# Reciprocals of the maxima as a power on GpSimd, all gate products on VectorE, and two down tiles turned ahead of q2

## The chip, the cores and the metric

The kernel runs on all 8 cores of one Trainium2 chip, each core on 128 of the 1,024 tokens. No core talks to another; every core reads all weights itself. The metric is the device time of the slowest core in microseconds, the median of several executions. All times below are microseconds unless marked ns. The engines are TensorE (PE; its weight loads PEld), VectorE (DVE), ScalarE (ACT), GpSimd (POOL) and SyncE (SP), which here only issues DMAs.

## What is computed

The inputs are x (2 x 512 x 1024), a context (2 x 1024 x 1024), quantization scales, and fp32 weights Wg and Wu (2752 x 1024) and Wd (1024 x 2752). All matrix products are on quantized values:

```python
x = x + matmul(fake_quant(layernorm(x)), fake_quant(ctx))        # uint8 grids
y = layernorm(x); y = y * rsqrt(mean(y*y) + EPS) * rmsnorm_weight
q, s = quant_act(y)                      # s = max|row| / 127, q = round(y / s)
Wq, ws = quant_w(W)                      # the same for each row of Wg, Wu and Wd
gate = (q @ Wgq.T) * s * wsg.T
up   = (q @ Wuq.T) * s * wsu.T
h = silu(gate) * up
q2, s2 = quant_act(h)
x = x + (q2 @ Wdq.T) * s2 * wsd.T
```

So each row of each weight matrix needs its largest magnitude, the reciprocal of it, a rounding to int8, and a turn (transpose) before TensorE can use it.

## The kernel before

The work of a core is a pipeline over weight tiles of 128 rows, written out by hand for each engine with semaphores.

**Gate and up weights.** 22 tiles i (IT = 22, the last of 64 rows), each with 128 rows of Wg and of Wu side by side (2048 floats, 1 MB). SyncE loads them into six slots in turn (`load_w`; four of them in the buffer w_slots, two in the space of wdT, so both names stand for a slot); the load of tile i waits until tile i - 6 is rounded. VectorE takes both maxima of a row (`weights(i)`, L489) and their reciprocals (L492, semaphore w_coef). GpSimd rounds the tile to int8 in two instructions (`round_w`, L288, buffer w_int). TensorE turns it, two int8 taken as one f16 (L669, into one of three PSUM buffers tp), and ScalarE copies it out as bf16 (`empty_w`, L335, w_words).

**Chunks.** Four tiles make a chunk c of 512 columns; there are NCH = 6, the last of 192. For each chunk TensorE multiplies q with the gate and then the up weights (`project`, L738), between the turns of the next chunk's tiles; even chunks go to the PSUM tile gu, odd ones to y_acc. The maxima of the weight rows are turned into a row too (L697) and read by ScalarE (L362, `read_gate_rows`, `read_up_rows`, buffer w_rows). The gate is multiplied by this row. For chunks 0 to 2 (POOL_GATES = 3) ScalarE first copies it out of PSUM (`copy_gate`, L357) and GpSimd multiplies (L295); for chunks 3 to 5 VectorE multiplies out of PSUM (L502). All of these signal gate_lin. Then ScalarE does the silu (L378), GpSimd the product with the up weights' row (`weigh_silu`, L301, silu_made), VectorE the hidden product with up (`hidden`, L510, h_made) and its maximum (L515). `project(c)` for the gate waits until chunk c - 2's gate has left PSUM, and for up until chunk c - 2's hidden product is made.

**Down weights.** Eight tiles j of w_down (128 x 2752, 1.4 MB), called d tiles here. They are loaded into w_words behind the weights, tile j when the chunks whose turned weights lie there are used up (up_mm); the last (LAST = 7) comes in four pieces. VectorE takes the maximum (`d_max`, L580), a clamp as a reduction with a preset column (`d_clamp`, L585) and the reciprocal (`d_invert`, L589, d_coef). GpSimd rounds in two parts of 1536 and 1216 columns (`round_d`, L308; the int8 lies in the space of w_slots, so the rows say w_slots), TensorE turns them, ScalarE copies them out (`empty_d`, L335, wdT). Of tile 7 VectorE rounds and copies one part.

**q2.** When h is complete VectorE makes its scale (`hidden_scale`, L593 to L595) and rounds part 0 (L598), ScalarE part 1 (L439). TensorE turns both (`turn_q2`), ScalarE copies them (q2T). Then `down(j)` multiplies with turned tile j (L755, 22 matmuls).

The order at the end is set by Q2_AFTER, the last d tile that is turned ahead of q2: here 0. Behind q2 TensorE does `turn_d(1)`, then for j = 2 to 6 `down(j - 2)` and `turn_d(j)`, then `down(5)`, the rows of d tiles 4 to 6 (`fill_d_rows(1)`), `turn_d(7)`, `down(6)`, `down(7)`. The results are scaled and added on VectorE in three groups (`finish`, L607, L610) and stored.

Of the kernel before, what the change touches and what calls it, by code (L numbers as in the profile page):

```python
# [837 lines left out]
```

## Time and profile before

| | |
|---|---|
| median of 3 runs | 145.91 us (145.1 to 146.9) |
| the profiled execution | 146.24 us |
| its span on the slowest core | 143.7 us (core 6; the cores lie between 140.2 and 143.7) |
| busy on core 6's page | PE 79.8, DVE 106.8, ACT 96.4, POOL 90.9 us |
| read from HBM by a core | 38.5 MB |
| mean DMA rate over the span | 273 GB/s |

The span is from the first to the last instruction of a core; the rest of the time lies around it. A row of the timeline gives the start in us from the span's start, the busy time of the row, the engine, the line, the operation, what it writes and reads, and how many instructions are merged (x2); in brackets the idle time of the engine ahead of it and what ended it. Instructions of an engine overlap a little in these records, so a start can lie before the end of the row above.

### The profile page before, as it was taken

The numbers are of one execution on the slowest core, as the hardware profiler recorded it, in microseconds if no ns is written. First come the engines' busy times: TensorE is split into PE (matmuls) and PEld (weight loads), VectorE is DVE, ScalarE is ACT, GpSimd is POOL, SyncE is SP. The second block draws the span as 40 slices with busy tenths as digits, with TensorE's granted clock in tenths as the row PEclk, the third lists the DMA queues.
The fourth block names the chain that finished last, engine by engine and source line by source line (L and its number), as shares of the span: only waits on it lengthen the run. The fifth ranks groups of instructions, "written<-read, shape, count | busy, mean of one in ns | idle before, by whom it ended". The sixth has DMA issues, their size and how long they took to land.

```text
span 143.5 us, 2250 instructions; the slowest of 8 cores (140.2 to 143.7 us)
## 1 busy us (share of the span) xinstructions
PE 79.8 (56%) x655; PEld 51.9 (36%) x655; DVE 106.8 (74%) x130; ACT 96.4 (67%) x87; POOL 90.9 (63%) x90
## 2 busy tenths in 40 slices
PE   1301476574840169945675576559833057888571
PEld 1200222222320046523342342335433047787571
DVE  1058343342698999999998797599999799999592
ACT  4204958476859625899788788769427259799850
POOL 3000478394960189569999999975594866888500
PEclk9999997768685555999999999999965555999998
DMA  4799999999999999999999999999999999700012
GB/s 20 191 303 340 338 297 340 322 363 333 338 343 340 345 322 251 308 322 297 299 327 317 327 322 260 259 408 308 322 319 312 347 335 318 270 8 5 2 73 75
DMA packets 5995, 39.20 MB, mean 273 GB/s; under 512 B 800, under 2 KB 1056, under 8 KB 1824
## 3 DMA queue, kind: packets, MB, share of 16 engines
q1 hardware_dynamic: 5984, 39.07, 85.0%
q8 instruction: 5, 0.08, 0.2%
q14 instruction: 6, 0.05, 0.1%
HBM read 38.54 MB, written 0.52 MB: 272 GB/s over the span
## 4 chain that ended last, share of the span: by engine, by line
DMA 27%; PE 17%; DVE 17%; issue 12%; POOL 11%; ACT 9%; SPq 4%; DVEq 1%; POOLq 0%; ACTq 0%
DMA w_words<-ctx 19%; POOL w_int L288 9%; DMA w_slots<-w_gate_up 8%; ACT wdT L335 6%; PE tp L669 5%; DVE w_amax L489 5%; PE y_acc L755 4%; PE gu L738 3%; DVE d_part L580 2%; SPq L235 2%; DVE x_t L546 1%; DVE h L510 1%; DVE wdT L651 1%; DVE w_slots L598 1%; PE row_ps L697 1%
## 5 line engine op out<-in xcount | busy, mean ns | idle before, releaser
L489 DVE TENSOR_REDUCE w_amax<-w_slots 128x2 f32<-128x2050 f32 (+1 forms) x16 | 36.6, 2288 | 13.7 <-DMA w_slots<-w_gate_up 13.4
L335 ACT ACTIVATE w_words<-tp 128x2048 bf16<-128x2048 int8 (+1 forms) x22 | 40.4, 1835 | 8.8 <-PE tp L669 8.5
L288 POOL TENSOR_SCALAR w_int<-w_slots,w_inv 128x1024 int8<-128x1024 f32 (+1 forms) x32 | 35.4, 1119 | 2.0 <-DVE w_inv L492 1.6
L308 POOL TENSOR_SCALAR w_slots<-w_words,d_inv 128x1216 int8<-128x1216 f32 (+1 forms) x15 | 22.3, 1500 | 8.8 <-DVE d_inv L589 5.6
L669 PE MATMUL tp<-ident,w_int 128*128 128x128 f16 (+1 forms) x176 | 17.7, 235 | 17.7 <-POOL w_int L288 17.6
L669 PEld LDWEIGHTS tp<-ident,w_int 128*128 128x128 f16 (+1 forms) x176 | 12.4, 106 | 29.0 <-issue 28.4
L580 DVE TENSOR_REDUCE d_part<-w_words 128x1 f32<-128x2752 f32 x7 | 21.1, 3014 | 0.0
L335 ACT ACTIVATE wdT<-tp 128x1536 bf16<-128x1536 int8 (+2 forms) x15 | 18.6, 1349 | 3.1 <-PE tp L669 3.1
L280 POOL TENSOR_SCALAR wdT<-wdT 128x1024 bf16<-128x1024 uint8 x8 | 8.3, 1043 | 19.5 <-ACT wdT L349 19.2
L288 POOL TENSOR_SCALAR w_int<-wdT,w_inv 128x1024 int8<-128x1024 f32 x12 | 13.3, 1120 | 8.0 <-DVE w_inv L492 8.0
L489 DVE TENSOR_REDUCE w_amax<-wdT 128x2 f32<-128x2050 f32 x6 | 13.7, 2289 | 3.9 <-DMA wdT<-w_gate_up 3.9
L349 ACT ACTIVATE wdT<-w_words,prm,cst 128x1024 uint8<-128x1024 f32 x8 | 9.6, 1233 | 7.3 <-DMA w_words<-ctx 7.3
L669 PE MATMUL tp<-ident,w_slots 128*128 128x128 f16 (+1 forms) x99 | 9.1, 250 | 8.3 <-DVE w_slots L598 7.0
L738 PE MATMUL gu<-w_words,qT 128*128 128x512 bf16 x48 | 13.0, 408 | 0.0
L362 ACT ACTIVATE w_rows<-row_ps 128x512 f32<-128x512 f32 (+3 forms) x15 | 8.1, 540 | 6.4 <-PE row_ps L697 4.0
L738 PE MATMUL y_acc<-w_words,qT 128*128 128x512 bf16 (+1 forms) x48 | 10.5, 354 | 2.9 <-DVE h L510 2.9
L755 PE MATMUL y_acc<-wdT,q2T 128*128 128x128 bf16 (+1 forms) x154 | 10.9, 232 | 1.6 <-ACT wdT L335 1.1
L717 PE MATMUL gu<-wdT,ones 128*128 128x512 bf16 x16 | 7.2, 543 | 7.1 <-POOL wdT L280 7.0
L669 PEld LDWEIGHTS tp<-ident,w_slots 128*128 128x128 f16 (+1 forms) x99 | 7.8, 117 | 9.0 <-issue 8.9
L755 PEld LDWEIGHTS y_acc<-wdT,q2T 128*128 128x128 bf16 (+1 forms) x154 | 9.8, 104 | 2.2 <-issue 2.2
L669 PE MATMUL tp<-ident,wdT 128*128 128x128 f16 x8 | 1.2, 299 | 14.8 <-ACT wdT L388 8.7
L697 PE MATMUL row_ps<-ident,w_amax 128*128 128x128 f32 (+1 forms) x44 | 8.1, 304 | 1.2 <-ACT w_rows L362 1.0
(98 smaller groups left out, 109.6 us busy)
## 6 DMA issues: line engine op xcount, KB each, us to landing
w_slots<-w_gate_up SPq DMA_DIRECT2D x15, 1024.0 KB, 12.2
w_words<-w_down SPq DMA_DIRECT2D x7, 1376.0 KB, 18.7
wdT<-w_gate_up SPq DMA_DIRECT2D x6, 1024.0 KB, 10.7
w_words<-ctx SPq DMA_DIRECT2D x4, 1024.0 KB, 19.0
w_words<-w_down SPq DMA_DIRECT2D x4, 344.0 KB, 16.9
x_t<-x SPq DMA_DIRECT2D x1, 512.0 KB, 6.4
w_slots<-w_gate_up SPq DMA_DIRECT2D x1, 512.0 KB, 11.0
out<-yw SPq DMA_DIRECT2D x1, 256.0 KB, 2.0
```

Of the source, the lines that this page charges most:

```text
L280: pool.tensor_scalar(ctx_q[:, k, :], ctx_int[:, k % CI, :], -CENTRE, 1.0, ALU.add, ALU.mult)\
L288: pool.tensor_scalar(w_int[0:rows(i), i % WQ, n * D:(n + 1) * D], w_floats(i)[:, n * D:(n + 1) * D], w_inv[0:rows(i), i, n:n + 1], Q_MAX7, ...
L308: pool.tensor_scalar(d_int[:, j % 2, part_cols(g)], d_stage[j][:, part_cols(g)], d_inv[:, j:j + 1], Q_MAX7, ALU.mult, ALU.mult).then_inc(d ...
L335: nc.scalar.activation(dst, turned(n, blocks, width, dt), ACT.Copy, bias=bias).then_inc(tp_emptied, 1)
L349: nc.scalar.activation(ctx_int[:, k % CI, :], ctx_pair[k // 2][:, k % 2 * D:(k % 2 + 1) * D], ACT.Identity, bias=prm[:, 3:4], scale=cst[:, ...
L362: nc.scalar.activation(dst, row_ps[:, 0:dst.shape[1]], ACT.Copy, scale=1.0 / Q_MAX7).then_inc(row_read, 1)
L489: nc.vector.tensor_reduce(w_amax[0:rows(i), i, :], with_pads, AX_X, ALU.max, apply_absolute_value=True).then_inc(w_maxed, 1)
L580: nc.vector.tensor_reduce(d_part[:, j, 0:1], d_stage[j], AX_X, ALU.max, apply_absolute_value=True).then_inc(d_maxed, 1)
L669: last = nc.tensor.transpose(tp[0:cols, n % TPS, b * P:b * P + part], words[:, at:at + cols], ident16[0:part, 0:part])
L697: last = nc.tensor.transpose(row_ps[:, b * P:b * P + part], column.to_broadcast([part, P]), ident32[0:part, 0:part])
L738: ins = nc.tensor.matmul(gate_up[c][:, n, 0:cols], qT[:, k, :], wT[c][:, n, k, :], start=(k == 0), stop=(k == KD - 1))
L755: last = nc.tensor.matmul(y, q2T[0:pair_rows(k), k, :], wdT[0:pair_rows(k), k, j * P:(j + 1) * P], start=(k == 0), stop=(k == 2 * IB - 1))
```

## The change

Five things are changed at once:

- The reciprocals of the weight maxima move from VectorE to GpSimd, at the head of `round_w`: a tensor_tensor of 128 x 2 with the operation power against a tile that holds -1. GpSimd waits for its own result.
- The clamps and reciprocals of the maxima of d tiles 0 to 6 move to GpSimd too, at the head of `round_d(j, 0)`: a tensor_scalar with a maximum, then the power, each awaited. Tile 7 keeps both on VectorE.
- All gate products are on VectorE, out of PSUM. ScalarE's three copies and GpSimd's three products are gone. VectorE does `gate(c)` behind tile 4c + 9 and `hidden(c)` behind tile 4c + 13.
- In VectorE's tail the gate of chunk 4 moves ahead of the second down maximum, and the silu of chunk 5 on ScalarE ahead of its down copies.
- Q2_AFTER is 1, so two d tiles are turned and copied ahead of q2. Behind q2 TensorE turns tile j first and then does the down products of DOWNS = (1, 1, 1, 1, 2).

The diff, cut to its core:

```diff
+        less_one = sb("less_one", [P, 2], F32)
...
-        Q2_AFTER = 0
+        Q2_AFTER = 1
...
+        DOWNS = (1,1,1,1,2)
...
             def round_w(i):
+                pool.wait_ge(w_maxed, i + 1)
+                pool.tensor_tensor(w_inv[0:rows(i), i, :], w_amax[0:rows(i), i, :], less_one[0:rows(i), :], ALU.pow)\
+                    .then_inc(w_coef, 1)
                 pool.wait_ge(w_coef, i + 1)
...
-            def gate(c):
-                cols = chunk_cols(c)
-                pool.wait_ge(gate_copied, c + 1)
-                pool.wait_ge(row_read, row_no["w", c, 0] + 1)
-                pool.tensor_tensor(g_buf[:, c % 2, 0:cols], g_buf[:, c % 2, 0:cols], w_rows[:, c % 2, 0, 0:cols], ALU.mult)\
-                    .then_inc(gate_lin, 1)
...
             def round_d(j, g):
-                pool.wait_ge(d_coef, j + 1)
+                if j < LAST and g == 0:
+                    pool.wait_ge(d_maxed, j + 1)
+                    pool.tensor_scalar(d_amax[:, j:j + 1], d_part[:, j, 0:1], SCALE_MIN * Q_MAX7, None, ALU.max)\
+                        .then_inc(d_clamped, 1)
+                    pool.wait_ge(d_clamped, j + 1)
+                    pool.tensor_tensor(d_inv[:, j:j + 1], d_amax[:, j:j + 1], less_one[:, 0:1], ALU.pow).then_inc(d_coef, 1)
+                pool.wait_ge(*((d_coef, j + 1) if j < LAST else (d_last_coef, 1)))
...
-                dve.wait_ge(w_maxed, i + 1)
-                nc.vector.reciprocal(w_inv[0:rows(i), i, :], w_amax[0:rows(i), i, :]).then_inc(w_coef, 1)
...
-            turn_d(Q2_AFTER + 1)
-            for j in range(Q2_AFTER + 2, LAST):
-                down(j - Q2_AFTER - 2)
+            done = 0
+            for j in range(Q2_AFTER + 1, LAST):
                 turn_d(j)
+                ahead = DOWNS[j - Q2_AFTER - 1]
+                for k in range(done, done + ahead):
+                    down(k)
+                done += ahead
                 if j == LAST - 2:
                     fill_d_rows(0)
-            down(LAST - 2)
             fill_d_rows(1)
```

Three places show how the instructions move. First VectorE behind the last weight tile, from the first down maximum on. Before (L580 is a d tile's maximum, L585 its clamp, L589 its reciprocal, L502 a gate, L510 a hidden product, L515 its maximum):

```order
L580 TENSOR_REDUCE d_part<-w_words 128x1
L585 TENSOR_REDUCE d_amax<-d_part 128x1
L589 RECIPROCAL d_inv<-d_amax 128x1
L580 TENSOR_REDUCE d_part<-w_words 128x1
L502 TENSOR_TENSOR g_buf<-gu,w_rows 128x512
L585 TENSOR_REDUCE d_amax<-d_part 128x1
L510 SCALAR_TENSOR_TENSOR h<-y_acc,s_act,g_buf 128x512
L589 RECIPROCAL d_inv<-d_amax 128x1
L515 TENSOR_REDUCE h_max<-h 128x1
L502 TENSOR_TENSOR g_buf<-y_acc,w_rows 128x192
L580 TENSOR_REDUCE d_part<-w_words 128x1
```

After (L570 is the maximum, L493 the gate, L501 and L506 the hidden product and its maximum):

```order
L570 TENSOR_REDUCE d_part<-w_words 128x1
L493 TENSOR_TENSOR g_buf<-gu,w_rows 128x512
L570 TENSOR_REDUCE d_part<-w_words 128x1
L501 SCALAR_TENSOR_TENSOR h<-y_acc,s_act,g_buf 128x512
L506 TENSOR_REDUCE h_max<-h 128x1
L493 TENSOR_TENSOR g_buf<-y_acc,w_rows 128x192
L570 TENSOR_REDUCE d_part<-w_words 128x1
L501 SCALAR_TENSOR_TENSOR h<-gu,s_act,g_buf 128x512
```

Clamps and reciprocals are gone and the gate of chunk 4 stands ahead of the second maximum.

Second GpSimd from d tile 0 to 2. Before (L308 rounds a part of a d tile, L301 is a silu product):

```order
L308 TENSOR_SCALAR w_slots<-w_words,d_inv 128x1536
L301 TENSOR_TENSOR g_buf<-g_buf,w_rows 128x512
L308 TENSOR_SCALAR w_slots<-w_words,d_inv 128x1216
L301 TENSOR_TENSOR g_buf<-g_buf,w_rows 128x512
L308 TENSOR_SCALAR w_slots<-w_words,d_inv 128x1536
L301 TENSOR_TENSOR g_buf<-g_buf,w_rows 128x192
L308 TENSOR_SCALAR w_slots<-w_words,d_inv 128x1216
```

After (L306 is the clamp, L309 the power, L313 the rounding, L300 the silu product):

```order
L306 TENSOR_SCALAR d_amax<-d_part 128x1
L309 TENSOR_TENSOR d_inv<-d_amax,less_one 128x1
L313 TENSOR_SCALAR w_slots<-w_words,d_inv 128x1536
L300 TENSOR_TENSOR g_buf<-g_buf,w_rows 128x512
L313 TENSOR_SCALAR w_slots<-w_words,d_inv 128x1216
L300 TENSOR_TENSOR g_buf<-g_buf,w_rows 128x512
L306 TENSOR_SCALAR d_amax<-d_part 128x1
L309 TENSOR_TENSOR d_inv<-d_amax,less_one 128x1
L313 TENSOR_SCALAR w_slots<-w_words,d_inv 128x1536
L300 TENSOR_TENSOR g_buf<-g_buf,w_rows 128x192
L313 TENSOR_SCALAR w_slots<-w_words,d_inv 128x1216
```

Two small instructions head each d tile, and each waits for the one ahead of it.

Third TensorE at the end. Before, from `down(4)` on (L669 turns, L755 is a down product of 22 matmuls, L697 turns maxima into a row):

```order
L755 MATMUL y_acc<-wdT,q2T 128x128 x22
L669 MATMUL tp<-ident,w_slots 128x128 x10
L669 MATMUL tp<-ident,w_slots 96x128
L755 MATMUL y_acc<-wdT,q2T 128x128 x22
L697 MATMUL row_ps<-ident,d_amax 128x128 x3
L669 MATMUL tp<-ident,w_slots 128x128 x10
L669 MATMUL tp<-ident,w_slots 96x128
L755 MATMUL y_acc<-wdT,q2T 128x128 x22
```

After, from `down(3)` on (L645 turns, L731 is the down product, L673 the row):

```order
L731 MATMUL y_acc<-wdT,q2T 128x128 x22
L673 MATMUL row_ps<-ident,d_amax 128x128 x4
L645 MATMUL tp<-ident,w_slots 128x128 x10
L645 MATMUL tp<-ident,w_slots 96x128
L731 MATMUL y_acc<-wdT,q2T 128x128 x44
L673 MATMUL row_ps<-ident,d_amax 128x128 x3
L645 MATMUL tp<-ident,w_slots 128x128 x10
L645 MATMUL tp<-ident,w_slots 96x128
```

The turn of d tile 6 stood between two down products; now one product and a row stand ahead of it and two products, one behind the other, behind it.

## Rows read from the trace of the kernel before

**Rows 1.** Busy time by stretch: PE, PEld, DVE, ACT, POOL, then PEclk, DMA share, GB/s.
```profile
60.00:76.00 16.00, 11.20 (x76) 6.28 (x74) 14.51 (x14) 14.15 (x13) 15.79 (x15) 0.89 1.00 323
...
116.00:123.00 7.00, 5.62 (x55) 5.23 (x56) 6.58 (x8) 5.06 (x5) 4.01 (x3) 0.54 0.93 314
123.00:136.00 13.00, 10.01 (x162) 9.16 (x159) 11.05 (x14) 12.95 (x11) 10.47 (x7) 1.00 0.07 27
```

**Rows 2.** DMA issues from 108 to 110.5 us: KB each, us to landing.
```profile
w_words<-w_down SPq DMA_DIRECT2D x4, 344.0 KB, 16.4
```

**Rows 3.** The chain that ended last: start, length, what.
```profile
123.17 1.23 PE y_acc L755 x22
...
130.35 2.09 ACT wdT L335 x2
...
135.46 0.50 ACT w_rows L362
...
137.52 1.76 DVE wdT L651
```

**Rows 4.** Timeline of ScalarE.
```profile
114.34 1.31 ACT L439 ACTIVATE w_slots<-h,m 128x1216 int8<-128x1216 f32 x1 [2.60 <-DVE m L595]
...
122.99 12.47 ACT L335 ACTIVATE wdT<-tp 128x1536 bf16<-128x1536 int8 x10 [0.83 <-PE tp L669]
```

**Rows 5.** Timeline of VectorE in the tail.
```profile
98.68 3.01 DVE L580 TENSOR_REDUCE d_part<-w_words 128x1 f32<-128x2752 f32 x1
...
102.16 3.02 DVE L580 TENSOR_REDUCE d_part<-w_words 128x1 f32<-128x2752 f32 x1
105.09 0.68 DVE L502 TENSOR_TENSOR g_buf<-gu,w_rows 128x512 f32<-128x512 f32 x1
...
112.58 0.42 DVE L510 SCALAR_TENSOR_TENSOR h<-y_acc,s_act,g_buf 128x192 f32<-128x192 f32 x1 [0.28 <-POOL g_buf L301]
...
114.35 1.71 DVE L598 TENSOR_SCALAR w_slots<-h,m 128x1536 int8<-128x1536 f32 x1
...
129.91 3.20 DVE L637 TENSOR_REDUCE d_part<-w_words 128x1 f32<-128x688 f32 x4
```

**Rows 6.** Timeline of GpSimd, weight stage and tail.
```profile
93.09 2.22 POOL L288 TENSOR_SCALAR w_int<-w_slots,w_inv 128x1024 int8<-128x1024 f32 x2 [1.32 <-DVE w_inv L492]
...
105.14 1.28 POOL L308 TENSOR_SCALAR w_slots<-w_words,d_inv 128x1216 int8<-128x1216 f32 x1
...
130.20 2.81 POOL L308 TENSOR_SCALAR w_slots<-w_words,d_inv 128x1536 int8<-128x1536 f32 x2 [0.68 <-PE tp L669]
```

**Rows 7.** Timeline of VectorE at weight tiles 5, 20 and 21.
```profile
46.24 2.29 DVE L489 TENSOR_REDUCE w_amax<-wdT 128x2 f32<-128x2050 f32 x1
...
92.69 0.17 DVE L492 RECIPROCAL w_inv<-w_amax 128x2 f32<-128x2 f32 x1
94.07 2.28 DVE L489 TENSOR_REDUCE w_amax<-w_slots 64x2 f32<-64x2050 f32 x1 [1.21 <-DMA w_slots<-w_gate_up]
```

**Rows 8.** Groups of GpSimd by form: count, busy us, mean ns, idle before.
```profile
L308 POOL TENSOR_SCALAR w_slots<-w_words,d_inv 128x1536 int8<-128x1536 f32 x7 | 10.8, 1548 | 7.9 <-DVE d_inv L589 4.0 <-PE tp L669 3.9
...
L301 POOL TENSOR_TENSOR g_buf<-g_buf,w_rows 128x512 f32<-128x512 f32 x5 | 6.3, 1270 | 0.3 <-ACT g_buf L378 0.3
...
L301 POOL TENSOR_TENSOR g_buf<-g_buf,w_rows 128x192 f32<-128x192 f32 x1 | 0.6, 592 | 2.4 <-ACT g_buf L378 2.4
L271 POOL TENSOR_SCALAR_AFFINE_SELECT ident<-ident 128x128 f32<-128x128 f32 x1 | 0.3, 294 | 0.2 <-POOL ones L268 0.2
...
L35 POOL MEMSET const-float32-1.0<- 128x1 f32 x1 | 0.1, 101 | 0.0
```

**Rows 9.** Timeline of TensorE at the end.
```profile
133.15 0.44 PE L669 MATMUL tp<-ident,w_slots 128*128 128x128 f16 x5 [0.76 <-POOL w_slots L308]
133.43 1.39 PE L755 MATMUL y_acc<-wdT,q2T 128*128 128x128 bf16 x22
136.21 0.51 PE L697 MATMUL row_ps<-ident,d_amax 128*128 128x128 f32 x3 [1.38 <-ACT w_rows L362]
```

More of the change, by code:

```diff
@@ L52, in build_program @@
     CTX_CHUNK = 3
+    HIDDEN_AT = 5
     W_BEFORE_Q = 5
-    POOL_GATES = 3
     LAST = KD - 1
@@ L268, in _ @@
             pool.memset(ones16[:, :], 1.0).then_inc(ident_made, 1)
-            pool.wait_ge(ident_made, 3)
+            pool.memset(less_one[:, :], -1.0).then_inc(ident_made, 1)
+            pool.wait_ge(ident_made, 4)
             for m in (ident32, ident16):
@@ L316, in _ @@
                 round_w(i)
-                if i >= 2 * PER and i % PER == 0 and i // PER - 2 < POOL_GATES:
-                    gate(i // PER - 2)
                 if i >= 2 * PER and i % PER == 2:
@@ L420, in _ @@
                     silu(NCH - 3)
-                if i in (W_BEFORE_Q, (c + 1) * PER) and i != W_BEFORE_Q or i == W_BEFORE_Q:
+                if i == W_BEFORE_Q or r == 0:
                     read_gate_rows(c)
@@ L431, in _ @@
             silu(NCH - 2)
+            silu(NCH - 1)
             for j in range(Q2_AFTER + 1):
@@ L434, in _ @@
                     empty_d(j, g)
-                    if (j, g) == (0, 1):
-                        silu(NCH - 1)
             act.wait_ge(h_coef, 1)
@@ L568, in _ @@
                 weights(i)
-                c = i // PER - 3
-                if c >= 0 and i % PER == 1:
-                    hidden(c)
-                    hidden_max(c)
-                if c + 1 >= POOL_GATES and i % PER == 1:
-                    gate(c + 1)
+                if i >= 2 * PER and i % PER == 1:
+                    gate(i // PER - 2)
+                if i >= 2 * PER + HIDDEN_AT and (i - HIDDEN_AT) % PER == 0:
+                    hidden((i - HIDDEN_AT) // PER - 2)
+                    hidden_max((i - HIDDEN_AT) // PER - 2)
             def d_max(j):
@@ L581, in d_max @@
                                         apply_absolute_value=True).then_inc(d_maxed, 1)
-            def d_clamp(j):
-                dve.wait_ge(d_maxed, j + 1)
-                nc.vector.tensor_reduce(d_amax[:, j:j + 1], d_part[:, j, 0:2], AX_X, ALU.max).then_inc(d_clamped, 1)
-            def d_invert(j):
-                dve.wait_ge(d_clamped, j + 1)
-                nc.vector.reciprocal(d_inv[:, j:j + 1], d_amax[:, j:j + 1]).then_inc(d_coef, 1)
             def hidden_scale():
@@ L613, in _ @@
             d_max(0)
-            d_clamp(0)
-            d_invert(0)
+            gate(NCH - 2)
             d_max(1)
-            gate(NCH - 2)
-            d_clamp(1)
             hidden(NCH - 3)
-            d_invert(1)
             hidden_max(NCH - 3)
@@ L639, in _ @@
             dve.wait_ge(d_maxed, LAST + 4)
+            dve.wait_ge(d_clamped, LAST)
             nc.vector.tensor_reduce(d_amax[:, LAST:KD], d_part[:, LAST, :], AX_X, ALU.max).then_inc(d_clamped, 1)
-            d_invert(LAST)
-            dve.wait_ge(d_coef, KD)
+            dve.wait_ge(d_clamped, KD)
+            nc.vector.reciprocal(d_inv[:, LAST:KD], d_amax[:, LAST:KD]).then_inc(d_last_coef, 1)
+            dve.wait_ge(d_last_coef, 1)
             dve.wait_ge(tp_filled, turn_no["d", LAST - 2, 0] + 1)
@@ L793, in _ @@
                     project(NCH - 1, n, k)
-            turn_d(0)
-            for j in range(1, Q2_AFTER + 1):
+            for j in range(Q2_AFTER + 1):
                 turn_d(j)
             turn_q2()
-            turn_d(Q2_AFTER + 1)
-            for j in range(Q2_AFTER + 2, LAST):
-                down(j - Q2_AFTER - 2)
+            done = 0
+            for j in range(Q2_AFTER + 1, LAST):
                 turn_d(j)
+                ahead = DOWNS[j - Q2_AFTER - 1]
+                for k in range(done, done + ahead):
+                    down(k)
+                done += ahead
                 if j == LAST - 2:
                     fill_d_rows(0)
-            down(LAST - 2)
             fill_d_rows(1)
```

18 lines of the change are left out of this document (3 added, 15 removed).

## The prediction, made before the changed kernel ran

> **What bounds the kernel now.** I read the page's busy times first, then the table by stretch, the chain and the timelines. Over the whole span no engine stands out: VectorE is busy 74% of it, ScalarE 67%, GpSimd 63%. The table by stretch [rows 1] splits it. In the stretches up to 123 us the DMA share is 0.93 and more, so until then the loads set the pace. From 60 to 76 us GpSimd is busy too, 15.79 of 16 us, because it works off a backlog. From 123 to 136 us the loads are over (share 0.07), and ScalarE is busy 12.95 of 13 us.
>
> The last quarter of w_down's last tile is issued near 110 us and lands 16.4 us later [rows 2], at about 126.3. What can be won is therefore in the 17.4 us behind that. The chain that ended last [rows 3] shows what they hold: ScalarE's copies of turned down tiles one behind the other, the row copy L362 behind them, then the last copy on VectorE. ScalarE does ten such copies in 12.47 us without a gap (1.25 each) and ends them at 135.46 [rows 4].
>
> Two engines run just ahead of it. VectorE takes one maximum per down tile with a clamp and a reciprocal behind it: from 98.68 to 102.16, 3.48 us a tile, and 2.93 where neither follows, from 102.16 to 105.09 [rows 5]. It ends the last maxima at 129.91 + 3.20 = 133.11. GpSimd rounds a down tile in 2.80 us and finishes tile 6 at 130.20 + 2.81 = 133.01 [rows 6]. So three engines reach the end within about 2.5 us of each other, and a change that relieves two of them is worth only what the third allows.
>
> **VectorE.** It loses 22 reciprocals of 0.17 us behind the weight maxima (3.7 us, and the waits between) and gains three gate products of 0.68 (2.0 us), as its own at 105.09 [rows 5, 7]. What that saves is hidden: before the maximum of tile 21 VectorE waits 1.21 us for the load [rows 7], and the load comes no earlier. In the tail the saving counts. Behind tile 21's maximum, which still begins at 94.07, one reciprocal (0.28 us) is gone, so the first down maximum starts at 98.4. Its own clamp and reciprocal are gone (0.55), the gate of chunk 4 moves ahead of the second maximum (0.60). The hidden product of chunk 3 needs the silu product of GpSimd, below. It starts at 105.35; maximum 2 then starts at 107.05, and with the durations of before the hidden product of chunk 5 starts at 111.45 where it stood at 112.58 [rows 5]. That makes the scale of h, its rounding and all behind it 1.13 us earlier: rounding at 113.2 instead of 114.35 [rows 5], maximum 3 from 114.86 to 117.85. Four maxima at 2.93 instead of 3.48 bring the end of the last maxima to about 129.9, 3.2 us earlier than before.
>
> **ScalarE.** Three copies of 0.60 leave it in the middle, under waits. Down tile 1 (two copies, 2.5 us) moves from behind q2 to ahead of it, where ScalarE waits 2.60 us for the scale of h [rows 4]. With q2's copies 1.13 us earlier, at 116.0 to 118.55, ten copies of 1.25 would end at 131.0 instead of 135.46. That is the gain the reordering could give: 4.4 us.
>
> **GpSimd pays.** No row shows a power on GpSimd. Its lowest row is the memset of 128x1, 0.10 us. The products over 512 and 192 columns take 1.27 and 0.59 [rows 8]; the line through both gives 0.19 at two columns, and the whole product over 512, 1.27 us, is my upper bound. I take 0.25: 0.19 and the affine select's 0.29 are the nearest, and a power does more per element than a product. The roundings of 1536 and 1216 columns, 1.55 and 1.28 [rows 6, 8], put a tensor_scalar of one column at 0.27; this is the clamp. Each result is awaited on the same engine: the affine select began 0.2 us after the memset it waited for [rows 8]. From VectorE to GpSimd it is about 0.2 too: the reciprocal of tile 20 ends at 92.86, the rounding starts at 93.09 [rows 6, 7].
>
> - A weight tile costs 0.25 + 0.20 = 0.45 more, 22 of them 9.9 us, against three gates of 1.27 saved. From tile 5 (its maximum runs from 46.24 to 48.53, so the power starts at 48.7 [rows 7]) the roundings run 17 x (2.22 + 0.45) plus three silu products, 3.8 us [rows 6, 8]: they would end at 97.9. But tile 21's maximum ends at 96.35 as before, so its rounding ends at 99.2. Both are before 101.6, where down tile 0's maximum reaches GpSimd. So this stage costs nothing. The cover ends where 90.2 + 17 x (power + 0.20) passes 101.6, at a power of 0.47 us; beyond it 0.1 us more costs 1.7.
> - A down tile costs clamp 0.27, wait 0.20, power 0.25, wait 0.20: 0.92, so 3.72 us a tile against 3.48 before. Down tile 0: 101.6 + 0.92 = 102.5, rounding to 104.05, silu of chunk 3 to 105.3, which is what the hidden product above waits for. Tile 3: its maximum ends at 117.85, 0.2 to GpSimd, 0.92, 2.80: 121.8. Tiles 4, 5 and 6 at 3.72 each: 132.9. That is 0.1 before the 133.01 of [rows 6], although VectorE is over 3 us ahead by then.
>
> Queued behind the first wait of a down tile on GpSimd are both roundings; TensorE's turning waits for them, and ScalarE for TensorE.
>
> The GPSIMD Engine Reference of the Trainium skill (section Elementwise — side-by-side cycle accounting) puts about 12 cycles on an element with a data-dependent branch, at 1.2 GHz. For 2 columns of the 16 partitions that a core of GpSimd owns this would be an estimate of 0.32 us on top, by which the power would be 0.51 us and the time 147 us instead of my sum; nothing in the trace of before shows it either way. By that rule the case would be the lower end of rival A below.
>
> **TensorE at the end.** Now each tile is turned before a down product, and behind tile 6 stand two down products instead of one (the order of TensorE's rows in the section on the change) ahead of the rows and of tile 7. Tile 6's second half turns at 133.05 to 133.5. Two products (1.23 to the next one, 1.39 for the last [rows 3, 9]) end at 135.9; then come the rows, at 136.21 before [rows 9]. ScalarE is through at 134.9 for 135.46. So the later of the two sets it, TensorE, and everything behind (rows, turning tile 7, VectorE's copy of 1.76, the last product, scaling, store) moves by 136.2 - 135.9 = **0.3 us**. Every 0.1 us more on the power moves it by 0.5: once in the silu of chunk 3 ahead of q2, once in each of tiles 3 to 6.
>
> Sum against the profiled execution: 146.24 - 0.3 = 145.9. That execution is 0.33 above the median of the three runs, 145.91, so the forecast for the median is **145.6 us**.
>
> **The rivals.**
> A. The power or the code behind it is dear on GpSimd: slower. Up to 0.47 us a power adds 5 x 0.22 = 1.1: 146.7. Beyond it every 0.1 adds 0.5 + 1.7 = 2.2. A power of 0.7 gives 146.7 + 5.1 = 151.8; one of 1.27, the whole 512-column product, 164. It decides at 0.57 us, where 148.8 is passed. For it: the stretch from 60 to 76 us shows GpSimd with next to no idle time [rows 1], so nothing absorbs it there. Against it: the small GpSimd rows are all under 0.3. I give it 0.30, and 0.26 of this above 148.8.
> B. GpSimd's small instructions are almost free, and the tail gets the gain of the reordering. With clamp and power at the 0.10 of the memset each tile is 0.32 cheaper, 1.6 us in all: 144.0. With the waits hidden too (0.4 a tile, 2.0 us) it is 142.0; ScalarE's 4.4 us is the floor of what is left, about 141.5. For it: VectorE is 3.2 us ahead. Against it: the 0.20 us wait is in a row. Chance 0.20, and 0.16 under 143.0.
> C. Turning down tile 1 ahead delays q2. ScalarE must copy tile 1's second half (rounded at 112.05, copied 112.6 to 113.85) before it rounds h at 113.85 instead of 113.2. VectorE's half of h ends at 114.9 and is turned first, so this costs nothing unless tile 1 is over 1 us later, at a power of 0.75. This is part of A.
> My own case, the power between 0.10 and 0.47 and the clamp near 0.27, is 144.0 to 146.7 and has 0.50.
>
> **How the numbers follow.** 2% (2.9 us, 143.0 and 148.8) is about what a measurement of this kernel can tell from no change. Faster by more is B's 0.16. Slower by more is A's 0.26. The rest, 0.58, is within 2%. The range of 8 in 10 goes down to B's 142.0 and up to A at a power near 0.7, 151.0.
>
> **What would show it.** The mean of the two-column power on GpSimd: under 0.3 for my case, over 0.5 for A. The period of GpSimd's down roundings behind q2: 3.7 us. ScalarE's idle time between the last ten copies: gaps before GpSimd's roundings, no longer 12.47 us without one. The last maxima end near 130 instead of 133.1. TensorE's row transposes at 135.9. If ScalarE still copies without a gap from q2 on, my step on GpSimd is wrong; if the weight roundings reach tile 21 later than 101.6, the cover is gone.

## The result, and the profile after

| | before | after |
|---|---|---|
| median | 146.12 us (145.1 to 146.9, 4 runs) | 153.75 us (152.72 to 154.14, 4 runs) |
| ratio | | 1.0516 (95%: 1.043 to 1.0602) |
| the profiled execution | 146.24 us | 152.72 us |
| its span on the slowest core | 143.7 us | 150.4 us (core 0; the cores lie between 148.5 and 150.4) |

The changed kernel is 5.2% slower. The forecast was 145.6 us with a range from 142.0 to 151.0. Some executions of every kernel, the one before included, fall into a slower state of the chip; the medians here are over all executions, the ratios over the fast ones alone, so a ratio can differ a little from the quotient of two medians. The page of the changed kernel, busy times and then the chain by engine:

```profile
PE 83.5 (56%) x655; PEld 51.4 (34%) x655; DVE 102.3 (68%) x97; ACT 95.1 (63%) x84; POOL 108.5 (72%) x124
...
POOL 29%; DMA 26%; issue 20%; DVE 10%; PE 6%; SPq 4%; ACT 3%; POOLq 1%; DVEq 0%; ACTq 0%
```

GpSimd went from 90.9 to 108.5 us busy and is now the busiest engine and the longest part of the chain. The groups of GpSimd by form (as [rows 8]: count, busy us, mean ns, idle before) name the work that came:

```profile
L288 POOL TENSOR_TENSOR w_inv<-w_amax,less_one 128x2 f32<-128x2 f32 x21 | 14.7, 701 | 5.9 <-DVE w_amax L482 5.9
...
L309 POOL TENSOR_TENSOR d_inv<-d_amax,less_one 128x1 f32<-128x1 f32 x7 | 4.7, 665 | 1.0
L306 POOL TENSOR_SCALAR d_amax<-d_part 128x1 f32<-128x1 f32 x7 | 1.5, 220 | 0.6
```

A power over two columns takes 0.70 us where I had taken 0.25, and one over a single column mostly 0.57 (the mean of 0.67 holds one long case, shown at the end); the clamp takes 0.22 where I had 0.27. The timeline of GpSimd (as [rows 6]) shows where it lies:

```profile
50.39 0.70 POOL L288 TENSOR_TENSOR w_inv<-w_amax,less_one 128x2 f32<-128x2 f32 x1 [5.90 <-DVE w_amax L482]
...
53.50 0.70 POOL L288 TENSOR_TENSOR w_inv<-w_amax,less_one 128x2 f32<-128x2 f32 x1
...
104.72 2.20 POOL L294 TENSOR_SCALAR w_int<-w_slots,w_inv 64x1024 int8<-64x1024 f32 x2 [0.23 <-POOL w_inv L288]
107.01 0.22 POOL L306 TENSOR_SCALAR d_amax<-d_part 128x1 f32<-128x1 f32 x1
...
118.96 1.23 POOL L309 TENSOR_TENSOR d_inv<-d_amax,less_one 128x1 f32<-128x1 f32 x1
...
131.41 0.22 POOL L306 TENSOR_SCALAR d_amax<-d_part 128x1 f32<-128x1 f32 x1
...
135.46 0.22 POOL L306 TENSOR_SCALAR d_amax<-d_part 128x1 f32<-128x1 f32 x1
...
136.62 4.70 POOL L313 TENSOR_SCALAR w_slots<-w_words,d_inv 128x1536 int8<-128x1536 f32 x3 [0.23 <-POOL d_inv L309]
```

From 50.39 us on a weight tile takes GpSimd 53.50 - 50.39 = 3.11 us, with no pause between tiles, and the last is rounded at 104.72 + 2.20 = 106.92. VectorE has long been through its first down maximum by then (it waits from 102.19 on, below), so the clamp at 107.01 begins the moment GpSimd is free. A down tile takes 135.46 - 131.41 = 4.05 us where the forecast had 3.72. The first two of the three roundings from 136.62 on are tile 6's. The chain of the changed kernel gives the first of them 2.20 us, not 1.55:

```profile
136.62 2.20 POOL w_slots L313
```

With 1.28 for the second, tile 6 is rounded at 136.62 + 2.20 + 1.28 = 140.1; it was 133.01 [rows 6]. From 50.39 to 140.1 GpSimd's longest wait for another engine is 0.49 us, so over this whole stretch its own work sets its pace.

By stretch (columns as in [rows 1]) the same shows as engines waiting for GpSimd:

```profile
60.00:76.00 16.00, 9.41 (x70) 4.90 (x68) 14.45 (x9) 12.74 (x10) 14.84 (x16) 1.00 1.00 320
...
116.00:123.00 7.00, 2.97 (x27) 2.43 (x28) 6.21 (x10) 5.01 (x4) 6.54 (x7) 0.60 0.98 317
123.00:136.00 13.00, 8.80 (x112) 7.79 (x110) 12.12 (x9) 10.11 (x9) 11.37 (x15) 0.82 0.23 80
```

From 123 to 136 us ScalarE is busy 10.11 us instead of 12.95, and loads still run (DMA share 0.23 for 0.07), since by the program a load of w_down starts only when chunks are used up. VectorE in the tail (as [rows 5]):

```profile
107.06 0.69 DVE L493 TENSOR_TENSOR g_buf<-gu,w_rows 128x512 f32<-128x512 f32 x1 [4.87 <-ACT w_rows L358]
...
119.13 1.02 DVE L580 TENSOR_SCALAR w_slots<-h,m 128x1536 int8<-128x1536 f32 x1
...
131.77 3.19 DVE L611 TENSOR_REDUCE d_part<-w_words 128x1 f32<-128x688 f32 x4
```

It waits 4.87 us ahead of the gate of chunk 4, for a row of weight maxima: ScalarE reads it behind the copies of tiles that GpSimd rounds late. h is rounded at 119.13 instead of 114.35. ScalarE (as [rows 4]) and TensorE (as [rows 9]) at the end:

```profile
127.90 2.58 ACT L338 ACTIVATE wdT<-tp 128x1536 bf16<-128x1536 int8 x2 [1.09 <-PE tp L645]
...
139.55 2.58 ACT L338 ACTIVATE wdT<-tp 128x1536 bf16<-128x1536 int8 x2 [2.12 <-PE tp L645]
142.02 0.60 ACT L358 ACTIVATE w_rows<-row_ps 128x512 f32<-128x512 f32 x1
```

```profile
138.96 0.49 PE L645 MATMUL tp<-ident,w_slots 128*128 128x128 f16 x6 [1.33 <-POOL w_slots L313]
...
140.49 2.63 PE L731 MATMUL y_acc<-wdT,q2T 128*128 128x128 bf16 x44
142.96 0.49 PE L673 MATMUL row_ps<-ident,d_amax 128*128 128x128 f32 x3
```

Ten copies took 12.47 us without a gap [rows 4]; now ScalarE waits up to 2.12 us for a turn, and TensorE waits for GpSimd's rounding. The rows stand at 142.96 for 136.21 [rows 9], 6.75 us later, about the 6.5 us that the execution lost. The chain behind tile 6 runs by ScalarE's last copies and its row copy to VectorE, and not by TensorE's two products:

```profile
142.13 0.50 ACT w_rows L358
142.72 0.76 DVE yw L589
...
144.19 1.76 DVE wdT L627
```

### The profile page after: what moved, and what is told of

The parts are those of the page before. It is cut to its first block, busy times and chain, and to the rows that moved or that the text cites. A ratio compares the mean times of both kernels' runs of the same rounds, so it can differ in the third digit from the quotient of the medians.

```text
span 150.4 us, 2248 instructions; the slowest of 8 cores (148.5 to 150.4 us)
## 1 busy us (share of the span) xinstructions
PE 83.5 (56%) x655; PEld 51.4 (34%) x655; DVE 102.3 (68%) x97; ACT 95.1 (63%) x84; POOL 108.5 (72%) x124
## 4 chain that ended last, share of the span: by engine, by line
POOL 29%; DMA 26%; issue 20%; DVE 10%; PE 6%; SPq 4%; ACT 3%; POOLq 1%; DVEq 0%; ACTq 0%
DMA w_words<-ctx 18%; POOL w_int L294 14%; DMA w_words<-w_down 8%; POOL w_inv L288 6%; POOL w_slots L313 4%; POOL g_buf L300 3%; DVE d_part L570 2%; PE tp L645 2%; SPq L237 2%; ACT wdT L338 2%; DVE w_amax L482 2%; SPq L241 1%; DVE x_t L537 1%; PE gu L693 1%; DVE wdT L627 1%
## 5 line engine op out<-in xcount | busy, mean ns | idle before, releaser
L482 DVE TENSOR_REDUCE w_amax<-w_slots 128x2 f32<-128x2050 f32 (+1 forms) x16 | 36.0, 2283 | 13.9 <-DMA w_slots<-w_gate_up 13.7
L645 PE MATMUL tp<-ident,w_int 128*128 128x128 f16 (+1 forms) x176 | 19.3, 242 | 26.9 <-POOL w_int L294 26.7
L645 PEld LDWEIGHTS tp<-ident,w_int 128*128 128x128 f16 (+1 forms) x176 | 12.4, 106 | 40.8 <-issue 40.5
L338 ACT ACTIVATE wdT<-tp 128x1536 bf16<-128x1536 int8 (+2 forms) x15 | 19.2, 1320 | 7.2 <-PE tp L645 7.2
L313 POOL TENSOR_SCALAR w_slots<-w_words,d_inv 128x1216 int8<-128x1216 f32 (+1 forms) x15 | 21.6, 1447 | 1.5 <-POOL d_inv L309 1.5
L570 DVE TENSOR_REDUCE d_part<-w_words 128x1 f32<-128x2752 f32 x7 | 20.8, 3010 | 0.0
L288 POOL TENSOR_TENSOR w_inv<-w_amax,less_one 128x2 f32<-128x2 f32 (+1 forms) x22 | 15.4, 700 | 5.9 <-DVE w_amax L482 5.9
L645 PE MATMUL tp<-ident,w_slots 128*128 128x128 f16 (+1 forms) x99 | 9.6, 250 | 12.3 <-POOL w_slots L313 10.3
L294 POOL TENSOR_SCALAR w_int<-wdT,w_inv 128x1024 int8<-128x1024 f32 x12 | 14.2, 1198 | 1.4 <-POOL w_inv L288 1.2
L645 PEld LDWEIGHTS tp<-ident,w_slots 128*128 128x128 f16 (+1 forms) x99 | 7.6, 115 | 14.2 <-issue 14.1
L714 PE MATMUL y_acc<-w_words,qT 128*128 128x512 bf16 (+1 forms) x48 | 11.6, 377 | 0.4 <-DVE h L501 0.4
L731 PE MATMUL y_acc<-wdT,q2T 128*128 128x128 bf16 (+1 forms) x154 | 10.7, 232 | 0.5 <-ACT q2T L338 0.5
L731 PEld LDWEIGHTS y_acc<-wdT,q2T 128*128 128x128 bf16 (+1 forms) x154 | 9.9, 104 | 0.7 <-issue 0.7
L645 PE MATMUL tp<-ident,wdT 128*128 128x128 f16 x8 | 1.2, 299 | 12.6 <-ACT wdT L384 8.4
```

What stands on the lines that cost most here:

```text
L288: pool.tensor_tensor(w_inv[0:rows(i), i, :], w_amax[0:rows(i), i, :], less_one[0:rows(i), :], ALU.pow)\
L294: pool.tensor_scalar(w_int[0:rows(i), i % WQ, n * D:(n + 1) * D], w_floats(i)[:, n * D:(n + 1) * D], w_inv[0:rows(i), i, n:n + 1], Q_MAX7, ...
L313: pool.tensor_scalar(d_int[:, j % 2, part_cols(g)], d_stage[j][:, part_cols(g)], d_inv[:, j:j + 1], Q_MAX7, ALU.mult, ALU.mult).then_inc(d ...
L338: nc.scalar.activation(dst, turned(n, blocks, width, dt), ACT.Copy, bias=bias).then_inc(tp_emptied, 1)
L482: nc.vector.tensor_reduce(w_amax[0:rows(i), i, :], with_pads, AX_X, ALU.max, apply_absolute_value=True).then_inc(w_maxed, 1)
L570: nc.vector.tensor_reduce(d_part[:, j, 0:1], d_stage[j], AX_X, ALU.max, apply_absolute_value=True).then_inc(d_maxed, 1)
```

## The experiments

All times are medians, each kernel beside the kernel before on the same chip; ratios are to it. The kernel before had a median of 145.95 us beside experiments 1 to 4, 146.15 beside 5 to 8 and 145.08 beside 9 and 10.

**1. All reciprocals and clamps back on VectorE,** all else as changed.

```diff
-                pool.wait_ge(w_maxed, i + 1)
-                pool.tensor_tensor(w_inv[...], w_amax[...], less_one[...], ALU.pow).then_inc(w_coef, 1)
+                dve.wait_ge(w_maxed, i + 1)
+                nc.vector.reciprocal(w_inv[...], w_amax[...]).then_inc(w_coef, 1)
```

and the same for d_clamp and d_invert.

> The changed kernel with every reciprocal and clamp back on VectorE; the gates on VectorE, the two down tiles ahead of q2 and the new order of TensorE stay. Theory (the power is what costs): in the changed kernel the power over two columns took 0.70 us and its wait 0.23, and the rounding of weight tile 21 ended at 106.9 us instead of 99.1. Without them that rounding ends near 99 again, the scale of h comes about as before, and TensorE's two down products behind tile 6 set the end: GpSimd ends tile 6 at 132.7, rows at 135.6 for 136.2, so 0.6 us under the kernel before, 145 to 146 us. Rival (the reordering or the gates on VectorE cost): it stays 3 us or more above the kernel before, 149 or more.

Measured 145.35 us, ratio 0.9983 (0.9952 to 1.0014). The whole loss is in the moved reciprocals and clamps; gates and order together make no difference that can be measured. VectorE's timeline in the tail, two down maxima and the last tile's:

```profile
119.47 3.02 DVE L563 TENSOR_REDUCE d_part<-w_words 128x1 f32<-128x2752 f32 x1
...
122.96 3.02 DVE L563 TENSOR_REDUCE d_part<-w_words 128x1 f32<-128x2752 f32 x1
...
129.93 3.20 DVE L620 TENSOR_REDUCE d_part<-w_words 128x1 f32<-128x688 f32 x4
```

VectorE does a tile in 122.96 - 119.47 = 3.49 us without a pause and ends the last maxima at 133.13, as before [rows 5]. So it seems to bound the tail here; experiment 7 tests that.

**2 and 3. One half back at a time.** In 2 only the weight reciprocals are back on VectorE (the down powers stay on GpSimd), in 3 only the down clamps and reciprocals are (the weight powers stay). The edits are the two halves of that of 1.

> The changed kernel with the 22 weight reciprocals back on VectorE; the clamps and powers of down tiles 0 to 6 stay on GpSimd. Theory (the weight stage carries most of the loss): tile 21 is rounded near 99, down tile 0 starts near 101.6, and only the down tiles' heads remain: 0.22 + 0.15 + 0.58 + 0.23 = about 1.2 us a tile on GpSimd, a period of 4.05 us against 3.48, so about 4 x 0.57 - 0.6 + 0.7 = 2.4 us over the kernel before at the end: 147 to 149 us. Rival (the down tiles' heads carry it, as they are the last work on GpSimd): 151 or more.

> The changed kernel with the clamps and reciprocals of the down tiles back on VectorE; the 22 weight powers stay on GpSimd. Theory: the weight roundings still end at 106.9, so the down tiles start some 5 us late and VectorE's maxima of them, at 3.48 us a tile, end about 4 us late; less about 2 us of slack at the end this gives 148 to 151 us. Rival (only the down tiles' heads matter): 145 to 146.

Measured: 2 takes 147.79 us, 1.0144 (1.0115 to 1.0173); 3 takes 150.34 us, 1.0322 (1.0284 to 1.036). Both fall inside what was expected. The down clamps and powers cost 1.4%, the weight powers 3.2%, together 4.7 of the 5.2%. In 2 GpSimd's timeline shows the weights done at 98.15 and then a wait of 3.30 us for VectorE, as in the kernel before; the loss is in the tail alone, at 125.52 - 121.46 = 4.06 us a tile:

```profile
95.94 2.21 POOL L291 TENSOR_SCALAR w_int<-w_slots,w_inv 64x1024 int8<-64x1024 f32 x2 [0.26 <-DVE w_inv L482]
101.45 0.23 POOL L303 TENSOR_SCALAR d_amax<-d_part 128x1 f32<-128x1 f32 x1 [3.30 <-DVE d_part L569]
...
121.46 0.22 POOL L303 TENSOR_SCALAR d_amax<-d_part 128x1 f32<-128x1 f32 x1
...
125.52 0.21 POOL L303 TENSOR_SCALAR d_amax<-d_part 128x1 f32<-128x1 f32 x1
```

In 3 it is the other way round: the weights end late, and in the tail GpSimd waits again, since VectorE sets the pace of 3.48. The brackets name TensorE's turn, but VectorE's reciprocal (128.12 + 0.16 = 128.28) ends just ahead of the rounding at 128.51:

```profile
103.65 2.21 POOL L294 TENSOR_SCALAR w_int<-w_slots,w_inv 64x1024 int8<-64x1024 f32 x2 [0.23 <-PE tp L655]
...
128.51 2.80 POOL L307 TENSOR_SCALAR w_slots<-w_words,d_inv 128x1536 int8<-128x1536 f32 x2 [0.69 <-PE tp L655]
131.99 2.80 POOL L307 TENSOR_SCALAR w_slots<-w_words,d_inv 128x1536 int8<-128x1536 f32 x2 [0.68 <-PE tp L655]
```

**4. A multiplication where the power was,** with the same instructions, waits and order. It leaves out the reciprocals, so its scales are wrong and only its time is of use.

```diff
-   ..., less_one[...], ALU.pow)
+   ..., less_one[...], ALU.mult)
```

> The changed kernel with a multiplication where it has the power, so the rounded weights are not those of the reference; instructions, waits and order are the same. Theory (the power function itself is dear): a multiplication over two columns takes 0.2 us, as the line through the products of 592 and 1270 ns gives, a weight tile costs 0.45 us more and not 0.93, the weight roundings end near 99, and the time is that of my prediction, 145 to 147 us. Rival (any small instruction with two inputs on GpSimd takes 0.6 to 0.7 us): nothing changes, 153 to 154 us.

Measured 146.21 us, 0.9997 (0.9959 to 1.0034). GpSimd's groups by form:

```profile
L288 POOL TENSOR_TENSOR w_inv<-w_amax,less_one 128x2 f32<-128x2 f32 x21 | 4.1, 195 | 10.8 <-DVE w_amax L482 10.8
...
L309 POOL TENSOR_TENSOR d_inv<-d_amax,less_one 128x1 f32<-128x1 f32 x7 | 1.3, 190 | 1.0
```

This parts the two things that the change put on GpSimd. The instruction with its wait (0.195 and 0.23 us) is free at 29 places within the interval; the function, 0.70 - 0.195 = 0.51 us more over two columns, is the whole loss. This run is also the forecast's own case, a price between 0.10 and 0.47, and its time lies in the 144.0 to 146.7 us given for it. On GpSimd the last weight tile is rounded at 98.02 + 2.21 = 100.23 us, ahead of the first down clamp at 102.56, and a down tile takes 126.33 - 122.67 = 3.66 us for 3.72. But no gain over the kernel before is seen: by the forecast's prices a power of 0.19 gives 145.3 us, 0.996 of before, which is the edge of the interval.

**5. The order alone:** before, with Q2_AFTER = 1, DOWNS = (1, 1, 1, 1, 2) and TensorE's loop that uses them (shown in the section on the change). **6. The gates alone:** before, with all gates on VectorE and the new places of gate, hidden and silu. The second diff shows the gate call that goes from GpSimd's loop and the one that comes into VectorE's; the copies on ScalarE go too.

```diff
-        Q2_AFTER = 0
+        Q2_AFTER = 1
+        DOWNS = (1, 1, 1, 1, 2)
```

```diff
-    POOL_GATES = 3
+    HIDDEN_AT = 5
...
-                if i >= 2 * PER and i % PER == 0 and i // PER - 2 < POOL_GATES:
-                    gate(i // PER - 2)
...
+                if i >= 2 * PER and i % PER == 1:
+                    gate(i // PER - 2)
```

> The kernel before with only the order changed: two down tiles turned ahead of q2 and the down products behind the turns. The version with all reciprocals on VectorE came out at 0.998 of the kernel before. Theory (the order moves a wait, since VectorE's maxima at 3.48 us a tile feed GpSimd and it feeds TensorE; ScalarE now waits between its last copies): 0.993 to 1.000 of before, 145 to 146 us. Rival (the order gains 2 us or more and the gates on VectorE gave it back): 143 to 144 us.

> The kernel before with only the gates changed: all six products on VectorE, reciprocals on VectorE too, old order of TensorE. Theory: in the weight stage VectorE waits for loads, so the products are hidden, and the time is that of before within 0.5%, 145.2 to 146.6 us. Rival (they hold up the maxima and cost what the order gains): 147 or more.

Measured: 5 takes 145.02 us, 0.9947 (0.9908 to 0.9985); 6 takes 146.52 us, 1.0051 (1.0021 to 1.008), at the edge of the half per cent that was expected. Their effects are small and opposite, which is why they can't be seen together in experiment 1. ScalarE's timeline in 5 tells why so little of the 4.4 us arrives:

```profile
128.14 2.58 ACT L336 ACTIVATE wdT<-tp 128x1536 bf16<-128x1536 int8 x2 [0.69 <-PE tp L670]
131.62 2.58 ACT L336 ACTIVATE wdT<-tp 128x1536 bf16<-128x1536 int8 x2 [0.91 <-PE tp L670]
```

With down tile 1 copied ahead of q2 ScalarE has less to do than there is time for and waits; its pairs of copies start 131.62 - 128.14 = 3.48 us apart, which is VectorE's period. In 6 VectorE's first down maximum starts at 99.31 for 98.68 [rows 5], and the rounding of h at 115.13 for 114.35. Its timeline ahead of that maximum:

```profile
97.49 0.74 DVE L494 SCALAR_TENSOR_TENSOR h<-gu,s_act,g_buf 128x512 f32<-128x512 f32 x1
98.71 0.69 DVE L499 TENSOR_REDUCE h_max<-h 128x1 f32<-128x512 f32 x1 [0.47 <-DVE h L494]
99.31 3.01 DVE L563 TENSOR_REDUCE d_part<-w_words 128x1 f32<-128x2752 f32 x1
```

Here the gate of chunk 3 stands ahead of the hidden product and no longer behind its maximum, and VectorE waits 0.47 us for its own result. From the last weight reciprocal (ends at 96.74; 96.61 before) to the first down maximum it is 2.57 us for 2.07, so 0.50 of the 0.63 us arises at this place; from the first down maximum to the rounding of h it is 15.82 us for 15.67. The order alone does not bring the wait: it is there on all eight cores of experiments 1, 2, 6 and 7, and on none of the changed kernel and of experiments 3, 4 and 8, which have the same order. Its cause stays open.

**7. No clamp ahead of the reciprocals,** which stay on VectorE; gates and order as changed.

```diff
-                dve.wait_ge(d_maxed, j + 1)
-                nc.vector.tensor_reduce(d_amax[:, j:j + 1], d_part[:, j, 0:2], AX_X, ALU.max).then_inc(d_clamped, 1)
...
+                dve.wait_ge(d_maxed, j + 1)
+                nc.vector.reciprocal(d_inv[:, j:j + 1], d_part[:, j, 0:1]).then_inc(d_coef, 1)
...
+            def d_clamps(j0, j1):
+                nc.vector.tensor_scalar(d_amax[:, j0:j1], d_part[:, j0:j1, 0], SCALE_MIN * Q_MAX7, None, ALU.max)\
+                    .then_inc(d_clamped, 1)
```

> The version with all reciprocals on VectorE, with the clamp of a down tile's maximum taken off its path: the reciprocal is taken of the maximum as it is, and the clamped maxima that the output's row needs are made in two instructions for several tiles. (A row of w_down with only zeros would come out wrong.) Theory (behind the scale of h VectorE's period of 3.48 us per down tile sets the end): it falls by 0.26 to 3.2 us, four tiles give 1.0 us and the three ahead some 0.3: 143.8 to 144.6 us, 0.990 of before. Rival (GpSimd, ScalarE or the loads set the end): no change from 145.35.

Measured 143.28 us, 0.9837 (0.9785 to 0.9888). VectorE's timeline:

```profile
125.12 3.02 DVE L563 TENSOR_REDUCE d_part<-w_words 128x1 f32<-128x2752 f32 x1
...
128.38 3.20 DVE L626 TENSOR_REDUCE d_part<-w_words 128x1 f32<-128x688 f32 x4
```

The period falls from 3.49 to 128.38 - 125.12 = 3.26 us, the last maxima end at 131.58 for 133.13, and against experiment 1, which differs in this alone, the time falls by 1.5% (0.9837 for 0.9983), about 2 us. That is more than the expected 0.8 to 1.6 us; the traces show 1.55 of it. So VectorE's clamp was on the path of the tail; what relieves it pays, if GpSimd doesn't get the bill.

**8. Powers on every other weight tile** (8 of them, tiles 6 to 20), all else as in experiment 1.

```diff
+        POWERS = [i for i in range(W_BEFORE_Q + 1, IT, 2)]
```

> The version with all reciprocals on VectorE, with the reciprocals of 8 of the 22 weight tiles (6, 8, ... 20) as powers on GpSimd. It tests the cover that the prediction counted on: GpSimd has time until 101.6 us, where down tile 0's maximum comes. Theory: 8 x 0.93 = 7.4 us more work behind tile 5 ends the weight roundings at about 99 to 100, still under 101.6, so the time is that of the version without powers, 145 to 146 us. Rival (each power costs its share of the 4.7 us that 22 of them cost): 8/22 of it, 1.7 us, 147.

Measured 145.86 us, 1.0000 (0.9964 to 1.0037). GpSimd's timeline at the end of the weights:

```profile
93.16 0.70 POOL L291 TENSOR_TENSOR w_inv<-w_amax,less_one 128x2 f32<-128x2 f32 x1
94.09 4.39 POOL L299 TENSOR_SCALAR w_int<-w_slots,w_inv 128x1024 int8<-128x1024 f32 x4 [0.23 <-PE tp L663]
101.85 1.54 POOL L312 TENSOR_SCALAR w_slots<-w_words,d_inv 128x1536 int8<-128x1536 f32 x1 [3.37 <-DVE d_inv L581]
```

Powers at 0.70 + 0.23 us apiece, 7.4 us in all, are put on GpSimd and cost nothing. They go almost wholly into its waits for VectorE and TensorE inside the weight stage: the roundings end at 94.09 + 4.39 = 98.48 for 98.70 in experiment 1, and the pause ahead of the first down tile is 3.37 us for 3.85. The cover of the forecast is real, and it has an end, as experiment 3 shows.

**9. The order and no clamp,** the gates as before. **10.** The same with one down product instead of two behind tile 6: DOWNS = (1, 1, 1, 2, 1) for (1, 1, 1, 1, 2).

> The kernel before with the order changed (0.995 of before alone) and the clamps of the down tiles off VectorE's path; gates stay as they were, three on GpSimd. (A row of w_down with only zeros would come out wrong.) Theory (gates on VectorE cost half a per cent, and clamp and order add up): 0.984 of the version with gates on VectorE becomes 0.978 to 0.984, 142.4 to 143.8 us. Rival (the gains overlap, as GpSimd and TensorE come next): 0.990 and more, 144.7.

> The same with DOWNS = (1, 1, 1, 2, 1), so that one down product and not two stand between the turn of tile 6 and the rows. Theory of the prediction (TensorE's two products behind tile 6 set the end, by 0.5 us over ScalarE): 0.3 to 0.5 us faster than with (1, 1, 1, 1, 2), if two products and a row fit into the wait between tiles 5 and 6. Rival (ScalarE's row copy behind tile 6 sets the end, and the second product ahead of tile 6 delays its turn): the same or 0.5 us slower.

Measured: 9 takes 143.01 us, 0.9872 (0.9814 to 0.9931); 10 takes 144.51 us, 0.9961 (0.9918 to 1.0004). 9 and 7 are the fastest kernels here, and their intervals overlap. In microseconds 9 is where it was expected, but its ratio lies above the expected 0.978 to 0.984 and just under its rival's 0.990, and the interval holds both. So no gain from leaving three gates on GpSimd is shown, and whether clamp and order add up stays open. TensorE's timelines, 9 and then 10:

```profile
130.14 0.44 PE L677 MATMUL tp<-ident,w_slots 128*128 128x128 f16 x5 [0.76 <-POOL w_slots L309]
130.42 2.63 PE L763 MATMUL y_acc<-wdT,q2T 128*128 128x128 bf16 x44
132.88 0.49 PE L705 MATMUL row_ps<-ident,d_amax 128*128 128x128 f32 x3
```

```profile
127.27 2.63 PE L763 MATMUL y_acc<-wdT,q2T 128*128 128x128 bf16 x44
...
130.17 0.78 PE L677 MATMUL tp<-ident,w_slots 128*128 128x128 f16 x11
...
134.09 0.51 PE L705 MATMUL row_ps<-ident,d_amax 128*128 128x128 f32 x3 [1.91 <-ACT w_rows L363]
```

In 10 the second product stands ahead of tile 6, which is turned at 130.17 instead of 128.89; ScalarE's last copies start at 130.76 for 129.48, and TensorE then waits 1.91 us for ScalarE's row copy. The prediction's theory, 0.3 to 0.5 us faster, is out; its rival had the mechanism, ScalarE's copies and row copy behind tile 6, and with 0.5 us too small a size: the medians are 1.5 us apart, the last copies 1.28. The two intervals overlap a little (0.9918 to 0.9931). Two products behind tile 6 are the better place.

## Why the prediction was wrong

The step that failed is "I take 0.25" for the power, in the part on GpSimd. It was taken from the line through the products over 512 and 192 columns and from the affine select. That line gave 0.19 for two columns, and experiment 4 measured 0.195 for a multiplication: the line prices an instruction that multiplies, to the hundredth, and says nothing about the function in it. My allowance for the function was 0.06 us; it is 0.51 over two columns and 0.38 over one. The range of the price, 0.10 to 1.27, held it, but the likeliest value lay at its lower end, with rows (affine select, memset) that compute no function either.

What hung on it, point by point:

- **Weight tiles.** "So this stage costs nothing" holds by the text's own formula up to a power of 0.47 and failed at 0.70. The formula, 90.2 + 17 x (0.70 + 0.20), gives 105.5; the trace has 106.92 on core 0, whose power of tile 5 stands at 50.39 in place of 48.7. On core 3 that power stands at 48.53 and the last tile is rounded at 105.06, so the formula is good and what it lacks is the late start of some cores, core 0 among them. The mechanism is confirmed from both sides: experiments 4 and 8 (cheap or few powers, nothing lost) and experiment 3 (22 powers, 3.2%).
- **Down tiles.** The head was 0.92 us; it is 0.22 + 0.15 + 0.57 + 0.23 = 1.17, and 0.08 stand between tiles, so the period is 4.05 and not 3.72. The forecast took one price for one and two columns. By rival A's 0.5 us for each 0.1, the 0.57 of one column is 0.32 over the 0.25 and worth 1.6 us; experiment 2, at 1.44% or 2.1 us over before, lies 2.4 us over the forecast's 0.3 under it. In the difference are the 0.08 between tiles and a pair of roundings that took 3.34 us for 2.80, at 113.67 in experiment 2, beside VectorE.
- **Clamp and waits.** Near: 0.22 for 0.27, 0.15 to 0.23 for 0.20.
- **VectorE.** The maxima were to end near 130. They end at 131.77 + 3.19 = 134.96, because the gate of chunk 4 waits 4.87 us for a row that hangs on the late weights; the saving a tile was worth nothing, as the forecast said, with GpSimd behind it. That relieving VectorE alone is worth something, experiment 7 shows.
- **The gates.** Taken as hidden in the weight stage, with 0.6 us gained in the tail by the early gate of chunk 4; alone they cost 0.5% (experiment 6). The copies that they save ScalarE were under waits. Of the cost 0.50 us stand ahead of the first down maximum, with a wait of 0.47 us that was not foreseen and that the order alone does not explain.
- **TensorE.** As forecast, the rows follow the two products without a wait (142.96 behind 140.49 + 2.63, and the same in experiment 9). But "the later of the two sets it, TensorE" is a second step that missed: the chain goes from ScalarE's row copy (142.13) to VectorE (142.72) and its copy of tile 7 (144.19), and in experiment 9 it goes the same way. With one product moved ahead the time rises by 1.5 us, where this step wanted a gain (experiment 10). It put TensorE about 0.5 us over ScalarE and does not account for the loss.
- **Rival A** was the case that happened. At a power of 0.7 it gave 151.8 us for 153.75. Its price in the tail was too high by the 0.13 us that a power over one column is cheaper, five times, 0.65 us. What it missed is the late end of the weight roundings on core 0 (1.4 us, above) and two instructions that ran long beside VectorE, 0.65 us each (below). Together that is 2.7 - 0.65 = 2.05 us, near the 1.95 that are missing. Its chance of 0.30 was too small. The only argument against it was that "the small GpSimd rows are all under 0.3", and none of those rows computes a function.

The prediction's sentence on the GPSIMD Engine Reference of the Trainium skill (section Elementwise — side-by-side cycle accounting) came nearer, but partly by luck. It took the page's 12 cycles for an element with a data-dependent branch and counted all 32 numbers that a core of GpSimd has in two columns: an estimate of 0.32 us on top of a multiplication, a power of 0.51. (By rival A's prices that is 147.6 us and not the 147 it gives.) The same section has about 2.6 cycles an element for a tensor_tensor, and by this case's products that element is a column, all partitions of a core together: (1.27 - 0.59) us over 320 columns [rows 8] is 2.1 ns a column, an estimate of 2.6 cycles at the page's 1.2 GHz. Counted so, the 12 cycles give an estimate of 0.02 us for two columns. The measured excess is 0.51 over two columns and 0.57 - 0.19 = 0.38 over one, so the second column adds 0.13 us, and the other 0.25 us do not grow with the columns, as far as two sizes can tell. Whether the power's code branches at all no run here shows.

Left open: experiments 7, 9 and 10 leave out the clamp ahead of the reciprocal; a kernel that keeps it for every tile and yet takes it off VectorE's path was not tried.

## What to carry to other kernels

A row of the same instruction form prices a small operation only for the function that the row computes; measure the function by itself (here one run with a multiplication in its place) before it is put at 29 places. A small cost on an engine that waits in between is free up to a sum that can be worked out beforehand (here 8 powers, 7.4 us) and is paid beyond it, so the first question is how many times the price enters, not how small it is. And where one engine feeds the others at a fixed period (here VectorE with 3.48 us a tile), a better order of the others was worth half a per cent and a shorter period 1.5 per cent (experiments 5 and 7).

## What had not been expected of the hardware

- A power on GpSimd seems to have a large fixed part: 0.57 us for one column, 0.70 for two, against 0.19 and 0.195 for a multiplication. Only these two sizes were measured.
- GpSimd slows beside some VectorE instructions. The power at 118.96 took 1.23 us, and VectorE's rounding of h (L580, 119.13) runs beside it; all six others took 0.57 or 0.58. The rounding at 136.62 took 2.20 for 1.55, with VectorE's rounding of a part of tile 7 (136.38 to 137.40) beside it. All eight cores show the long power (1.22 or 1.23 us) and the long group of three roundings (4.70 or 4.71). Earlier, a rounding pair of weights took 3.18 us where the others take 2.21, while VectorE worked on two operands of 1024 columns (L537). The two timelines, GpSimd's and VectorE's:

```profile
41.31 3.18 POOL L294 TENSOR_SCALAR w_int<-wdT,w_inv 128x1024 int8<-128x1024 f32 x2 [0.23 <-PE tp L645]
```

```profile
41.93 1.58 DVE L537 SCALAR_TENSOR_TENSOR x_t<-x_t,h 128x1024 f32<-128x1024 f32 x1 [0.57 <-DVE x_t L533]
```

The GPSIMD Engine Reference (the Trainium skill, section Specifications) says that GpSimd shares its ports to SBUF with VectorE and collides with VectorE instructions that read two operands from SBUF or run in a mode that uses both ports; the rows here agree with that for L537, which reads two operands from SBUF. Whether VectorE's two roundings, with one operand each, ran in such a mode no row shows, and none of the cases was isolated by a run of its own.
